# The result leaves as a row of 64 values in place of a column, turned by a matmul with the identity

### What does this kernel compute?

```python
e = jnp.stack([tbl_0[ids[:, 0]], ..., tbl_38[ids[:, 38]]], axis=1)       # (512, 39, 16)
x0 = xk = e
for idx, (W, b) in enumerate([(w0, b0), (w1, b1), (w2, b2)]):
    z = relu(jnp.einsum('bhd,bkd,hks->bsd', x0, xk, W) + b[None, :, None])
    if idx != 2:
        xk = z[:, :64, :]
        direct.append(z[:, 64:, :])
    else:
        direct.append(z)
logit = jnp.sum(jnp.concatenate(direct, axis=1), axis=-1)               # (512, 256)
h = jnp.concatenate([logit, dense_ctx], axis=1)
h = jnp.maximum(h @ W_top1 + b_top1, 0.0)
h = jnp.maximum(h @ W_top2 + b_top2, 0.0)                               # (512, 256)
y = h @ W_top3                                                          # (512, 1)
```

### What was edited?

The sum of L485 goes into y_column, 64 partitions by 1. TensorE multiplies it, as the weights, by the 64x64 corner of the identity, and the product is a row of 64 values on partition 0 of bank 2. VectorE copies this row to SBUF into y, 1 partition by 64. The output transfer then reads one row of 256 bytes and writes it to an output tensor of shape 1x64. The host reshapes each core's output to a column.

```diff
-        y = sb("y", [BATCH, 1])
+        y_column = sb("y_column", [BATCH, 1])
+        y = sb("y", [1, BATCH])
...
+        y_row = banks[0:1, 2, 0:BATCH]
...
             sp.wait_ge(y_ready, 1)
-            sp.dma_start(out, y[:, :]).then_inc(written, 16)
+            sp.dma_start(out, y[0:1, :]).then_inc(written, 16)
             sp.wait_ge(written, 16)
...
             dve.wait_ge(h2_done, 1)
-            nc.vector.scalar_tensor_tensor(out=terms[:, :], in0=h2_sum, scalar=0.0, in1=wt3[:, :], op0=ALU.max, op1=ALU.mult, accum_out=y[:, :]).then_inc(y_ready, 1)
+            nc.vector.scalar_tensor_tensor(out=terms[:, :], in0=h2_sum, scalar=0.0, in1=wt3[:, :], op0=ALU.max, op1=ALU.mult, accum_out=y_column[:, :]).then_inc(y_dots, 1)
+            dve.wait_ge(y_turned, 1)
+            nc.vector.tensor_copy(y[:, :], y_row).then_inc(y_ready, 1)
...
             ins.then_inc(h2_done, 1)
 
+            pe.wait_ge(y_dots, 1)
+            nc.tensor.matmul(y_row, y_column[:, :], ident[0:BATCH, 0:BATCH], start=True, stop=True).then_inc(y_turned, 1)
+
...
-    out = nc.dram_tensor("out_y", [BATCH, 1], mybir.dt.float32, kind="ExternalOutput").ap()
+    out = nc.dram_tensor("out_y", [1, BATCH], mybir.dt.float32, kind="ExternalOutput").ap()
...
-    return _np.concatenate([result.results[core]["out_y"] for core in range(CORES)], axis=0)
+    return _np.concatenate([result.results[core]["out_y"].reshape(BATCH, 1) for core in range(CORES)], axis=0)
```

More of the change, by code:

```diff
@@ L209, in tower @@
         ones_ready = sem("ones_ready")
+        y_dots = sem("y_dots")
+        y_turned = sem("y_turned")
         y_ready = sem("y_ready")
```

### What did one profiled run look like?

How to read it: one execution, slowest core, us unless ns; L and a number is a source line. 1 busy time by engine, 2 the same in 40 slices (tenths; PEclk the granted TensorE clock), 3 DMA queues, 4 the chain that set the end, 5 groups by cost and what they waited for, 6 DMA issues and landing times.

```text
span 126.3 us, 1220 instructions; the slowest of 8 cores (123.1 to 126.3 us)
## 1 busy us (share of the span) xinstructions
PE 95.0 (75%) x298; PEld 55.7 (44%) x298; DVE 83.0 (66%) x84; ACT 60.7 (48%) x73; POOL 59.6 (47%) x40
## 2 busy tenths in 40 slices
PE   0000039699909999999999999999999997998400
PEld 0000023264304554646746565486766685675100
DVE  0631350438149859994989999987999999933100
ACT  0007600077185736395779916669845783321000
POOL 2487798778000000069149250998467399400000
PEclk9999999999995999999999999999999999998555
DMA  2899800750000000000000000000000000000000
GB/s 29 220 316 299 253 13 5 180 200 8 3 0 3 0 0 0 0 3 5 0 0 0 0 0 0 0 0 5 3 0 0 0 0 3 0 0 0 0 0 0
DMA packets 2294, 4.88 MB, mean 39 GB/s; under 512 B 879, under 2 KB 1264, under 8 KB 2160
## 3 DMA queue, kind: packets, MB, share of 16 engines
q1 hardware_dynamic: 1504, 4.65, 12.0%
q0 software_dynamic: 640, 0.17, 2.2%
q10 hardware_dynamic: 144, 0.00, 0.1%
HBM read 4.82 MB, written 0.00 MB: 38 GB/s over the span
## 4 chain that ended last, share of the span: by engine, by line
PE 51%; POOL 11%; issue 9%; DVE 9%; ACT 5%; DMA 4%; POOLq 3%; DVEq 0%; ACTq 0%
PE banks L511 29%; POOL emb L269 9%; PE banks L525 5%; PE banks L503 5%; PE banks L521 4%; PE banks L522 4%; POOLq L112 3%; DVE raw L443 3%; PE banks L609 2%; DMA emb<-in_tables,rows 2%; ACT banks L313 2%; ACT high L310 2%; DMA ids<-in_ids 2%; DVE whole L438 2%; POOL low L276 2%
## 5 line engine op out<-in xcount | busy, mean ns | idle before, releaser
L276 POOL TENSOR_TENSOR low<-raw,high 128x1024 fp32r<-128x1024 f32 x14 | 36.8, 2647 | 40.1 <-ACT high L310 40.1
L511 PE MATMUL banks<-whole,w_whole 128*128 128x512 f32 (+1 forms) x92 | 43.1, 611 | 3.0 <-DVE whole L438 3.0
L310 ACT ACTIVATE high<-raw 128x1024 fp32r<-128x1024 f32 x24 | 25.2, 1056 | 17.4 <-DVE raw L443 16.9
L438 DVE TENSOR_TENSOR whole<-x,banks 128x1024 f32<-128x1024 f32 (+2 forms) x20 | 23.2, 1188 | 10.4 <-ACT banks L313 6.8
L443 DVE TENSOR_TENSOR raw<-x,banks 128x1024 f32<-128x1024 f32 x24 | 28.3, 1209 | 0.7 <-ACT banks L313 0.7
L511 PEld LDWEIGHTS banks<-whole,w_whole 128*128 128x128 f32 (+1 forms) x92 | 17.7, 195 | 21.8 <-issue 20.8
L269 POOL DMA_INDIRECT emb<-in_tables,rows x20 | 22.1, 1106 | 8.0 <-issue 5.1
L521 PE MATMUL banks<-high,w_high 128*128 128x512 f32 x48 | 22.3, 465 | 0.0
L522 PE MATMUL banks<-high,w_low 128*128 128x512 f32 x48 | 19.0, 395 | 0.0
L555 PE MATMUL banks<-w_whole,ident 120*128 120x512 f32 x6 | 5.5, 1083 | 17.8 <-DVE w_low L404 17.8
L313 ACT ACTIVATE banks<-banks,small 32x512 f32<-32x512 f32 (+1 forms) x24 | 15.5, 646 | 4.3 <-PE banks L511 2.6
(11 more groups left out here) (41 smaller groups left out, 40.4 us busy)
## 6 DMA issues: line engine op xcount, KB each, us to landing
x<-in_split SPq DMA_DIRECT2D x1, 1024.0 KB
wt<-in_wt SPq DMA_DIRECT2D x2, 512.0 KB
w_whole<-in_whole SPq DMA_DIRECT2D x1, 768.0 KB
x<-in_split SPq DMA_DIRECT2D x1, 512.0 KB, 7.2
w_whole<-in_w SPq DMA_DIRECT2D x1, 420.0 KB, 4.7
w_rev<-in_w_rev SPq DMA_DIRECT2D x1, 420.0 KB, 6.0
emb<-in_tables,rows POOLq DMA_INDIRECT x20
w_whole<-in_whole SPq DMA_DIRECT2D x1, 256.0 KB
```

The source lines that it names most:

```text
L276: pool.tensor_tensor(low[0:m, n % PART_SLOTS, 0:u], raw[0:m, n % RAW_SLOTS, 0:u], high[0:m, n % PART_SLOTS, 0:u], ALU.subtract).then_inc(l ...
L310: act.activation(high[0:m, n % PART_SLOTS, 0:u], raw[0:m, n % RAW_SLOTS, 0:u], ACT.Copy).then_inc(high_ready, 1)
L438: nc.vector.tensor_tensor(whole[0:m, k % WHOLE_SLOTS, 0:u], lhs, rhs, ALU.mult).then_inc(whole_ready, 1)
L511: ins = nc.tensor.matmul(z_sum, w_whole[0:m, WHOLE_AT[layer, t], :], whole[0:m, k % WHOLE_SLOTS, u], start=(start and u == 0), stop=(stop ...
```

### How fast was the old version?

| | before |
|---|---|
| time, median of 3 runs | 127.4 us (126.43 to 128.66) |
| time of the profiled execution | 128.15 us |
| span of its slowest core (core 1) | 126.3 us |
| spans of its 8 cores | 123.1 to 126.3 us |
| PE busy | 95.0 us (75%) |
| DVE busy | 83.0 us (66%) |
| ACT busy | 60.7 us (48%) |
| POOL busy | 59.6 us (47%) |
| output transfer L256, issue to landing, core 1 | 7.0 us |

### Did it help?

The kernel now needs 4.0% less time.

| | before | after |
|---|---|---|
| time, median | 127.41 us (126.43 to 128.66, 4 runs) | 121.86 us (121.33 to 122.10, 4 runs) |
| ratio to before | | 0.9595, 95% interval 0.9512 to 0.9679 |
| span of the slowest core in the profiled execution | 126.3 us | 120.2 us |
| end of the last sum to end of the span, median of 8 cores | 7.06 us | 2.22 us |
| SyncE's last wait, median of 8 cores (lowest to highest) | 6.2 us (5.8 to 6.5) | 0.85 us (0.8 to 0.9) |

A forecast was written before the change was run, and what follows sets the result against it. The prediction took the kernel's end to be bound by the output transfer's landing, with nothing overlapping: 127.4 - 4.6 (faster landing) + 0.9 (added steps) = 123.7 us, 2.9% faster, range 122.5 to 125.6.

The forecast's parts named there:

- the path ends with the transfer: After the last sum: no engine busy, nothing overlaps, SyncE waits 6.5 us for the output alone, so savings and additions count in full.
- the added matmul, copy and handovers cost 0.9 us: Between last sum and output issue, in series: matmul about 0.5 us, copy under 0.28, two handovers of 0.1 or so.
- one piece of 256 bytes would land like two small reads: Output transfer: lands in about 2.4 us instead of 7.0, saving 4.6; if 3.5 us, the gain is 2.6 us.
- the 7.0 us from issue to landing before were the price of writing in pieces of 4 bytes: Old output transfer, 64 pieces: reads with 14 and 60 times the bytes landed in 2.2 and 2.4 us, leaving small writes.
- The strongest rival: Output transfer: 7.0 us confirms any write, however cut; added steps come on top, 128.3 us; no separate chance given.

### Why was the prediction right about the way and wrong about the size?

The main cause of the gain: 64 writes of 4 bytes into the same 256 bytes of memory took 5 us longer to be confirmed than the same writes 512 bytes apart, and the program ends with that confirmation. When only the places were changed, so that each of the 64 pieces landed 512 bytes from the next, with neither the matmul nor the copy, the last wait fell from 6.2 to 1.2 us and the kernel took 122.19 us, 0.9648 of before (126.59 us beside it); the change itself measured 121.86 us, 0.9595 of before. The change gets the same gain by writing a single piece, with a last wait of 0.85 us.

**That the path ends with the transfer, and that what is saved or added there counts in full: right.** The time from the end of the last sum to the end of the span fell from 7.06 to 2.22 us at the median of the cores, 4.84 us. The time fell by 5.2 us by the ratio, with an interval from 4.1 to 6.2 that holds it, and by 5.55 us between the medians.

**That the added matmul, copy and handovers cost 0.9 us: right.** The slowest core has 0.91 us from the end of the sum to the issue, where there had been 0.08, so 0.83 us more; at the median of the cores it was 0.74 more. With the turn in place and the column sent as before, the kernel took 127.08 us, 1.0033 of before (0.9996 to 1.0070), so these steps bought nothing by themselves.

**That one piece of 256 bytes would land like two small reads at the start of the program, in about 2.4 us, and 4.6 us would be saved: this is the step that failed.** The reads were the wrong yardstick. One piece of 256 bytes landed 1.1 us after its issue, which is less than half of those 2.4 us, and at the median of the cores the transfer fell from 6.7 to 1.1 us, by 5.6. With this term the sum is 127.4 - 5.6 + 0.8 = 122.6 us, and with the 5.9 us between the slowest core of before and that of after (7.0 - 1.1) it is 122.3; both lie within the 121.2 to 123.3 us that the interval gives. What set the time of the reads was not tried. They have 128 partitions, and writes took longer with more pieces even where these did not disturb one another: 1.1 us from issue to landing for one, 1.3 for 16, 1.7 for 64 that lay apart. They also have larger loads right behind them, which the output has not. The Trainium skill, "DMA: Bandwidth & Descriptors", section "Latency and other measured facts", gives about 800 ns as the least time of a round trip to memory; the 1.1 us measured here are in keeping with it.

**That the 7.0 us from issue to landing before were the price of writing in pieces of 4 bytes: wrong as a reason, although it led the right way, in part by luck.** The bytes and the number of pieces were rightly ruled out by the two small reads, but "it writes, in pieces of 4 bytes" was what was left only because the place of the pieces had not been thought of. 64 pieces of 4 bytes in rows of their own waited 1.2 us; 16 pieces side by side (a quarter of the results) waited 1.0 us; 64 pieces of 512 bytes (terms in place of the results) waited 1.3 us; 64 pieces in groups of 4, the groups 512 bytes apart, waited 1.2 to 1.5 us. Only the kernels that put all 64 small pieces into one 256-byte stretch waited about 6 us, in the order of the partitions (5.8 to 6.5 us over the cores, and 5.4 to 6.1 with the turn ahead) and in another order alike (5.8 to 6.4 us, time 1.0014 of before). The Trainium skill, "DMA: Bandwidth & Descriptors", section "Specifications", says that below 512 bytes a DMA engine reads, modifies and writes. No run here shows that step; what the runs show is that a small write by itself carries no such price as 5 us.

**The strongest rival, that any write's confirmation costs 7 us, which would have made it 128.3 us: refuted** by the 0.85 us of wait after the change.

What stays open: where between 16 pieces in 64 bytes (harmless) and 64 pieces in 256 bytes (5 us) the delay sets in, whether it needs more pieces in all or several from each DMA engine, how far apart the pieces must lie (nothing between 256 bytes in all and 512 bytes from piece to piece or group to group was tried), and in which part of the path to memory the pieces wait for one another.

### What carries over to other kernels?

Look at the last transfer of a short kernel: if a few hundred bytes take several microseconds from issue to landing and nothing follows, look at when the reports arrive; here most of the time lay between the last packet sent and the last report, and it was worth 4%. Pieces of 4 bytes from 64 partitions should not land in one stretch of 256 bytes: either make one row of them, which cost 0.7 to 0.8 us of matmul, copy and handovers here, or only spread them in the output tensor, 512 bytes apart, which needs no added step but a tensor of 128 times the size, and came to 0.9648 of before (0.9574 to 0.9721), against 0.9595 (0.9512 to 0.9679) with the turned row. Sixteen such pieces waited only 1.0 us and need neither. Take the price of a write from a write and not from reads that run in another stage.

### What did the runs show of the hardware that was not expected?

- 80 packets of 4 bytes were sent within 0.25 us in both layouts, yet the reports of the 16 DMA engines came over 5.5 us (120.52 to 126.04) when the data lay in one 256-byte stretch, and over 0.22 us (119.73 to 119.95) when it lay 512 bytes apart. A busy share of DMA engines or a count of packets shows nothing of this; both kernels have 2294 packets.
- The delay is not proportional to the pieces: 16 of them side by side, with 16 reports as well, waited 1.0 us, 64 of them 6.2 us.
- 32 KB from 64 partitions waited 1.3 us and 256 bytes from one partition 0.85 us. At this size the bytes cost less than the way in which they are laid.
- The issue of a transfer takes longer the finer its pattern: 0.25 us for one row, 0.33 for 16 pieces, 0.50 for 64 and 0.62 for 64 pieces in a pattern of two dimensions.
